# Order of loads and of first denominators between convolution and attention in a vision block

### Which function is being tuned?

```python
x = x + conv(_ln_c(x))          # layer norm over channels, linear attention, projection, batch norm
t = _to_tokens(x)
t = t + ffn(_ln_t(t))           # a top-1 mixture of 8 experts
# conv, on 8 images of 256 channels x 64 x 64:
qkv = conv2d(x, w_qkv)                                     # 1x1, 768 channels
agg = conv2d(conv2d(qkv, w_dw, padding=2, groups=768), w_pw, groups=96)
q, k, v = ...                   # relu(q), relu(k), v of qkv and of agg, heads of 8 channels
vk = einsum('bgdn,bgen->bgde', [v, 1], k)
out = einsum('bgde,bgen->bgdn', vk, q)
out = out[:, :, :8] / (out[:, :, 8:] + 1e-15)
out = conv2d(out, w_proj)                                  # then batch norm
```

### What was edited?

The last q rows come back in five loads instead of three, and the first x tiles of the attention (of this image and of the next) are loaded after the second pair of the last chunk instead of after the last q rows. TensorE's first denominators take both position halves of three column groups before they wait for the fourth. The second part of `fold` and the bias activation (`out`) come after these denominators in the order of all engines. Reciprocals are taken in two halves of 256 columns; those of a later pair of steps are spread over two steps. The first step's `var` moves into the second step.

```diff
-        if t + 1 == NCHUNK:
-            ph["fold"](1)
...
+    ph["den"](0)
+    ph["fold"](1)
     ph["out"]()
-    ph["den"](0)
-    ph["recip"](0)
+    for half in range(2):
+        ph["recip"](0, half)
     for s in range(NT + 3):
...
+        if more and s == 1:
+            ph["var"](0)
         if more and 1 <= s <= NT:
             ph["inverse"](s - 1)
         if more and s < NT:
             ph["mu"](s)
-        if s % 2 == 0 and s + 2 < NT:
-            ph["recip"](s // 2 + 1)
+        if s // 2 * 2 + 2 < NT:
+            ph["recip"](s // 2 + 1, s % 2)
...
-        if more and s < NT:
+        if more and 1 <= s < NT:
             ph["var"](s)
...
-                    for p in (last - 1, last):
+                    for p in range(max(first, last - 1), last + 1):
                         hold(sp, qe_out[p % 2], (b * 8 + 4 * h + p // 2) * 16 + 32)
...
-                    if p == 4:
-                        q_back(1, 0, 3)
-                    if p == 6:
-                        q_back(1, 4, 5)
-                q_back(1, 6, 7)
-                if more:
-                    load_x(b, 0)
-                load_x2(0)
+                    if p == 1:
+                        if more:
+                            load_x(b, 0)
+                        load_x2(0)
+                    if p in (2, 4, 6):
+                        q_back(1, p - 2, p - 1)
+                q_back(1, 6, 6)
+                q_back(1, 7, 7)
...
-                    for par in range(2):
-                        for c in range(4):
+                    there, late_ = ((0, 1, 2), (3,)) if r == 0 else ((0, 1, 2, 3), ())
+                    for par, c in [(i, c) for cs in (there, late_) for i in range(2) for c in cs]:
                             if r == 0 and par == 0 and c >= 2:
-                                pe.wait_ge(q_in[c - 2], (b * (1, 3)[c - 2] + (1, 3)[c - 2]) * 16)
+                                pe.wait_ge(q_in[c - 2], (b * (1, 5)[c - 2] + (1, 5)[c - 2]) * 16)
...
-                def recip(r):
-                    dve.wait_ge(den_out, b * (NT // 2) + r + 1)
-                    link(V.reciprocal(den[r % 2], den[r % 2]))
+                def recip(r, half):
+                    part = den[r % 2][:, 256 * half:256 * half + 256]
+                    if half == 0:
+                        dve.wait_ge(den_out, b * (NT // 2) + r + 1)
+                        V.reciprocal(part, part)
+                        return
+                    link(V.reciprocal(part, part))
                     link(V.tensor_copy(rec[r % 2][:, 0, :], den[r % 2]))
```

### Where does the old version spend its time?

The page is one execution under the profiler, slowest core; times in us unless marked ns, Lnnn a source line. Parts: engine busy times, 40 slices in busy tenths (PEclk is TensorE's granted clock), DMA queues, the critical chain, the costliest instruction groups (busy, mean ns, idle before and its releaser), DMA issues. The chain is left out here.

```text
span 6056.5 us, 99062 instructions
## 1 busy us (share of the span) xinstructions
PE 5385.6 (89%) x33380; PEld 4450.0 (73%) x33380; DVE 3539.1 (58%) x5687; ACT 2850.2 (47%) x4642; POOL 2429.5 (40%) x1947
## 2 busy tenths in 40 slices
PE   6978898998998999899899899978999999999975
PEld 4766776776676777677677667767888888888864
DVE  4446556555655655655665565555666666666652
ACT  2333343433433444343344344436666677666642
POOL 2332442433433244243343333423555655555650
PEclk8999999999999999999999999988999999999987
DMA  5863333324423323332432432424444544444329
GB/s 165 243 197 102 124 108 120 117 82 148 138 82 129 125 91 135 112 124 94 125 127 71 140 128 80 134 75 140 151 154 155 161 152 153 152 156 140 116 93 404
DMA packets 481568, 824.31 MB, mean 136 GB/s; under 512 B 53181, under 2 KB 342022, under 8 KB 479104
## 3 DMA queue, kind: packets, MB, share of 16 engines
q1 hardware_dynamic: 424064, 698.98, 35.7%
q0 software_dynamic: 39680, 86.67, 4.4%
q10 hardware_dynamic: 17408, 33.56, 1.4%
HBM read 510.92 MB, written 331.11 MB: 139 GB/s over the span
## 5 line engine op out<-in xcount | busy, mean ns | idle before, releaser
L568 POOL TENSOR_TENSOR toep<-dwt,pwt 128x512 f32<-128x512 f32 x512 | 689.2, 1353 | 983.8 <-PE V L723 954.5
L1427 PE MATMUL H<-rowt,w 128*128 128x512 f32 x3408 | 839.0, 403 | 54.0 <-ACT hid L1496 45.6
L1439 PE MATMUL Y<-w,hid 128*128 128x256 f32 x6816 | 820.0, 280 | 0.0
L1427 PEld LDWEIGHTS H<-rowt,w 128*128 128x128 f32 x3408 | 645.0, 192 | 225.3 <-ACT hid L1496 67.0
L1439 PEld LDWEIGHTS Y<-w,hid 128*128 128x128 f32 x6816 | 807.5, 188 | 0.1
L668 PE MATMUL G<-xn,wq 128*128 128x512 f32 x1536 | 691.9, 606 | 33.9 <-DVE grid L1087 13.5
L723 PE MATMUL V<-conv_hi_a,toep_hi_a 128*128 128x256 f32 x2048 | 622.0, 304 | 88.0 <-issue 88.0
L723 PE MATMUL V<-conv_in,toep_hi_a 128*128 128x256 f32 x2048 | 596.6, 291 | 0.0
L668 PEld LDWEIGHTS G<-xn,wq 128*128 128x128 f32 x1536 | 290.0, 194 | 389.5 <-issue 332.8
L723 PEld LDWEIGHTS V<-conv_hi_a,toep_hi_a 128*128 128x128 f32 x2048 | 396.2, 193 | 119.5 <-issue 118.9
L1386 POOL TENSOR_TENSOR res<-res,val 128x1024 f32<-128x1024 f32 x71 | 301.9, 4252 | 373.5 <-DVE val L1532 371.9
(11 more groups left out here) (206 smaller groups left out, 11703.3 us busy)
## 6 DMA issues: line engine op xcount, KB each, us to landing
spill<-grid SPq DMA_DIRECT2D x192, 578.0 KB, 2.8
conv_in<-spill SPq DMA_DIRECT2D x384, 289.0 KB, 4.1
w1s<-in_w SPq DMA_DIRECT2D x71, 1024.0 KB
w2s<-in_w SPq DMA_DIRECT2D x71, 1024.0 KB, 5.9
xt<-in_x SPq DMA_DIRECT2D x128, 512.0 KB, 3.8
slots<-q SPq DMA_DIRECT2D x81, 536.0 KB, 10.6
rows<-slots SPq DMA_DIRECT2D x71, 536.0 KB, 3.6
q_rows<-qe SPq DMA_DIRECT2D x128, 256.0 KB, 2.8
```

The lines of the kernel that those rows point to most:

```text
L568: nc.gpsimd.tensor_tensor(matrices(n // 2)[0][:, n % 2, :, :].rearrange("p q (c s) -> p q c s", c=8), dwt[:, t_ % 2, g, :].rearrange("p (q ...
L1427: last = mm(Hb[f % 4][:, :], w1[par][hw][:, k, 128 * f:128 * f + 128], rowt[par][hx][:, k, :], start=k + hw + hx == 0, stop=k + hw == 2)
L1439: last = mm(Yb[i][:, 256 * (j % 2):256 * (j % 2) + 256], hid[par][hh][:, f, 128 * j:128 * j + 128], w2[par][hw][:, f, :], start=f + hh + h ...
```

### How long did it take before?

| | us |
|---|---|
| time, median of 3 (lowest to highest) | 6046.86 (6040.7 to 6049.77) |
| profiled execution, its own time | 6058.37 |
| span of the profiled execution | 6056.5 |
| TensorE busy (matmul) | 5385.6, 89% |
| VectorE busy | 3539.1, 58% |
| ScalarE busy | 2850.2, 47% |
| GpSimd busy | 2429.5, 40% |
| mean granted TensorE clock | 0.956 |

### What was predicted before the run?

TensorE was taken as the bound, with idle time at the passage to win. Terms 1.5 + 1.4 + 0.5 + 2 to 2.5 us, less knock-on waits, gave about 5 us an image, 40 for eight: 6007 us, range 5975 to 6037.

### What happened to the run time?

The kernel now needs 0.6% less time.

| | before | after |
|---|---|---|
| time, median of 5 runs each, us | 6044.73 (6038.72 to 6049.77) | 6005.96 (5997.17 to 6016.44) |
| span of the profiled execution, us | 6056.5 | 6013.2 |
| TensorE busy, us | 5385.6 | 5378.2 |
| mean granted TensorE clock | 0.956 | 0.961 |

The ratio is 0.994, with a 95% interval of 0.9919 to 0.996: the kernel is faster by 0.4 to 0.8%, some 39 us by the medians.

What follows compares the result with a forecast made beforehand.

Steps and rivals of the forecast that it cites:

- The bound: Passage from each image's convolution to its attention: TensorE sets the pace, 89% busy; its idle time there can be won.
- The wait for the last q rows: TensorE before the last column group: last load brings one pair of rows instead of two, 1.5 us an image.
- The eviction of the first denominators: ScalarE, third image: no longer behind the 2.71 us of xb activations, it starts about 1.4 us sooner.
- The fold: Four matmuls leave the convolution for under the reciprocal; TensorE, not VectorE, may end the wait: 0.5 us gained.
- The halved reciprocals and the later variance: Attention steps: about 1.7 us of VectorE freed, mostly eaten; some 2.5 of 3.4 us removed; 2 to 2.5 counted.
- The strongest way to be slower: 1 MB of early x transfers delays q stores, convolution banks free late: 4 us lost an image, about 6080; slower 0.06.

Runs made afterwards that it cites:

- the second comparison: The whole change, unaltered, measured and profiled once more against the kernel before, on the same chip: ratio 0.9921 (0.9895 to 0.9948).

### Why was the prediction right in time, and which of its terms were wrong?

The main cause of the gain is that TensorE passes from each image's convolution to its first projection in less time: 274.3 us for eight images before, 235.5 and 234.5 in two profiles after. The last q rows come back sooner, with the loads changed (13.4 us in eight images), the eviction of the first denominators no longer stands behind the bias activation (9.8), and the stretch from the first attention matmul to the first projection is shorter (15.6). The 38.8 and 39.8 us agree with the 38.8 us by which the median fell and with the 41.0 of the second comparison. That they agree so closely is in part chance, since the stretches outside the passages scatter by 10 to 15 us from profile to profile. About 40 us were forecast, and the kernel at 6007 us; it took 6006.

Point by point:

- The bound was read rightly. TensorE's idle time in the passage was what could be won, and shortening it moved the time: the profiled span fell by 43.3 us, TensorE's busy time by 7.4.
- The wait for the last q rows was to fall by 1.5 us an image for half the bytes in the last load. From the convolution's end to the fourth column group it fell by 1.7 us (81.2 to 67.8 in eight). The size was right, the reason only in part: over eight images the smaller load gave 4.5 us, and the last store, which the load waits for, came back 8.7 us sooner. That part was not foreseen, and why it came is open.
- The eviction of the first denominators was to start 1.4 us sooner. From the fourth column group to the first attention matmul it took 81.4 us before and 71.6 after, 1.2 us an image. The change does this twice over: the early x tiles alone bring it to 71.4, and the denominators ahead of the bias activation, with the fold left where it was, to 71.1. Only one of the two counts in the sum. Taken alone, the earlier and smaller loads shortened the passage by 26.8 us, the new order of denominators, fold and bias activation by 21.9, and the halved reciprocals with the later variance by 2.3: 51.0 in all, and together 38.8.
- The fold, matmuls moved from the last convolution to behind the first denominators, was put at 0.5 us an image, because TensorE, at a granted clock of 0.66, might then end the wait for the reciprocals in VectorE's place. In the whole change this step failed: TensorE still waited for them in all eight images of the first profile, by 4.1 us in sum. With the fold put back into the convolution, the stretch with the reciprocals took 71.4 us in eight images, against 71.6: fold and second denominators fit under VectorE's work. With the new order alone it did come to pass, in five of eight images, at 0.67 to 0.72, and the stretch took 9.05 to 9.26 us there against 8.58 to 8.97 in the others. Nor was the fold's place in the convolution dear: with it gone, 7 waits for the convolution's matrices appear (28 instead of 21, 48 instead of 39.5 us). What the move does bring in the passage, 0.65 to 0.78 us an image, comes in the next stretch. So the 0.5 us came near by luck.
- The halved reciprocals and the later variance were put at 2 to 2.5 us an image. This term failed. With these alone the time did not change (ratio 0.9994, interval 0.9978 to 1.0011); the wait for the squares fell by 23.6 us to 4.2, but those for the next image's mean, for its subtraction and for the reciprocals grew by 24.2. Only the last image, which no layer norm follows, gained: 4.3 us. The reading that a wait which vanishes is worth its length was the mistake.
- That stretch, from the first attention matmul to the first projection, did get shorter in the whole change, by 15.6 us in eight images, 2 us an image, so the sum came out: luck, for it came by another cause. The first seven images took 101.1 us before and 90.0 and 88.7 after; with the new order alone, without halves or variance, they took 89.9. So the order is enough for it. Part of it comes with either way of freeing the eviction: 95.0 with the loads alone, 94.1 with the order but without the fold's move. In the last image the halves do count: 10.6 us before, 9.4 with the order alone, 6.1 in the whole change. That they add nothing to the rest in the first seven is likely by these numbers, but the whole change without them was not run.
- The strongest way to be slower, x transfers that hold up the q stores, did not come: with the loads alone the stretch up to the fourth column group got shorter, 71.1 us against 81.2.

Why the order shortens the stretch from the first attention matmul to the first projection is open. The clock's part is seen in rows, but no run isolated it. In that stretch TensorE was granted 0.62 to 0.70 before, image by image, and 0.81 to 0.85 after in the first seven. Over the first seven images of all eight profiles, the 13 stretches granted less than 0.70 took 13.8 to 15.0 us, and the 22 granted 0.80 or more took 12.0 to 13.4; which of the two leads to the other is not shown. In the third image before, the denominators' matmuls took 0.59 us each before 9 us of idle time, at a granted clock of 1.00, and 1.06 after it, at 0.50: the lower of TensorE's two levels, 1.2 and 2.4 GHz.

```profile
1441.16 0.59 PE L780 MATMUL V<-q,dn 128*32 128x512 f32 x1
1450.81 1.06 PE L780 MATMUL V<-xn,dn 128*32 128x512 f32 x1 [9.05 <-DMA xn<-q_rows]
```

The Trainium skill, "TensorE: Matmul & The Clock Gate", Part 1, says that the engine is held at the lower one by default and that activity releases it; the trace agrees, with the 1.06 and 0.59 us.

What a single pair of profiles says beyond that is to be taken with care: the mixer was 58.3 us shorter in the first profile of the change and 37.1 in the second, and the untouched stages behind it took anything from 1945.7 to 1961.0 us.

### What carries over to other kernels?

When several waits stand in a row before a passage, price them by the stretch between two fixed points of the bounding engine, not by the sum of the waits: 72.9 us of waits went here and 39 us of time. Two changes that take away the same wait count once. The same stretches measured with each part alone show it (51.0 us apart, 38.8 together); the times, 13, 20 and 4 us apart and 39 together, are too coarse to. Moving a small piece of work out of a busy-looking stretch gains there only what that stretch doesn't spend waiting for another engine: 0.7 of 2.25 us in the image read here. What else the move brings may show only in the stretch behind the wait.

### What was not expected of the hardware?

Untouched code scattered by more than a third of the effect: the experts and the last transposition took 1945.7 to 1961.0 us in eight profiles. A repeated profile of the same kernel shifted its mixer's end by 21.2 us (4052.5 and 4073.7), while the passages agreed within 1 us.

In the third image a load of 256 KB into 16 partitions took 4.3 us from its issue to the waiting matmul, and one of 512 KB into 32 partitions 4.8 us; in a chain of store and load, halving the load is worth only the difference.
